# Attention stage: causal masks moved from TensorE to VectorE and GpSimd, one reciprocal for a batch, normalisation on ScalarE

**Profiler page.** One profiled execution on the slowest core, in us unless ns is written; L12 is line 12 of the kernel. 1 busy time (PEld: TensorE's weight loads), 2 busy tenths in 40 slices (PEclk: granted clock), 3 DMA queues, 4 the chain that ended last, 5 costly groups with the idle time before them and its releaser, 6 DMA issues. The chain is left out here.

```text
span 1814.0 us, 25387 instructions
## 1 busy us (share of the span) xinstructions
PE 1532.9 (85%) x9616; PEld 751.5 (41%) x9616; DVE 1334.1 (74%) x1798; ACT 931.6 (51%) x1188; POOL 184.7 (10%) x203
## 2 busy tenths in 40 slices
...
DMA packets 99085, 257.37 MB, mean 142 GB/s; under 512 B 13344, under 2 KB 38176, under 8 KB 95392
## 3 DMA queue, kind: packets, MB, share of 16 engines
...
## 5 line engine op out<-in xcount | busy, mean ns | idle before, releaser
L1560 PE MATMUL d_bank<-w_up_down,d_op 128*128 128x512 f16 x1152 | 250.1, 380 | 132.4 <-DVE d_op L1520 132.4
L864 PE MATMUL u_bank<-u_xp,w_up_down 128*128 128x512 f16 x1152 | 254.3, 384 | 19.0 <-ACT u_stage L1235 10.5
L864 PE MATMUL g_bank<-g_xp,g_w 128*128 128x512 f16 x1152 | 252.5, 381 | 20.5 <-DVE g_xp L1058 20.5
L581 ACT ACTIVATE a_pt<-a_sct 128x512 f32<-128x512 f32 x320 | 182.6, 595 | 135.8 <-PE a_sct L795 135.2
L1560 PEld LDWEIGHTS d_bank<-w_up_down,d_op 128*128 128x128 f16 x1152 | 113.0, 98 | 269.5 <-DVE d_op L1520 132.9
L663 DVE TENSOR_REDUCE a_mx<-a_sc 128x1 f32<-128x512 f32 (+2 forms) x384 | 178.0, 503 | 27.0 <-PE a_sc L771 25.6
L864 PEld LDWEIGHTS u_bank<-u_xp,w_up_down 128*128 128x128 f16 x1152 | 113.4, 99 | 159.6 <-ACT u_stage L1235 12.9
L864 PEld LDWEIGHTS g_bank<-g_xp,g_w 128*128 128x128 f16 x1152 | 113.1, 98 | 155.4 <-issue 23.3
L769 PE MATMUL a_sc<-a_ks,a_qs 96*128 96x512 f16 (+3 forms) x512 | 133.6, 303 | 14.9 <-DVE a_mx L663 11.1
L1033 ACT ACTIVATE g_stage<-g_bank 128x512 f32<-128x512 f32 x96 | 56.5, 596 | 157.2 <-PE g_bank L864 157.2
L1102 DVE TENSOR_REDUCE g_top<-g_stage 128x1 f32<-128x1536 f32 x32 | 56.1, 1753 | 109.4 <-ACT g_stage L1033 109.4
...
## 6 DMA issues: line engine op xcount, KB each, us to landing
...
```

The lines of the kernel that those rows point to most:

```text
L581: act.activation(pt[:, EXP_UNITS[e]], sct[(at(s_tfull, "exp", t, g, e) - 1) % 2][:], ACT.Exp, scale=EXP_SCALE).then_inc(s_exp, 1)
L864: last = pe.matmul(bank, left(a, c), right(z, c), start=n == 0, stop=n == 3 * chunks - 1)
L1560: last = pe.matmul(banks[st][:].rearrange("p (r n) -> p r n", r=C), op[:, c, a, j, cols], w[:, rows_of, z, ic % C, :], start=(c, j, a, z) ...
```

**Timings so far.**

| What | Value |
|---|---|
| median of 3 executions | 1814.8 us (1813.49 to 1816.1) |
| the profiled execution: its time, its span | 1815.75 us, 1814.0 us |
| TensorE matmul busy over the span | 1532.9 us, 85% |
| VectorE busy over the span | 1334.1 us, 74% |
| ScalarE busy over the span | 931.6 us, 51% |
| GpSimd busy over the span | 184.7 us, 10% |

**Task.**

```python
q, k = q * cos + _rotate_half(q) * sin, k * cos + _rotate_half(k) * sin
scores = jnp.einsum('bhsd,bhtd->bhst', q, k) * scale
causal = jnp.triu(jnp.ones((S, S), bool), k=1)
scores = jnp.where(causal[None, None], -jnp.inf, scores)
attn = jax.nn.softmax(scores, axis=-1)
out = jnp.einsum('bhst,bhtd->bhsd', attn, v)
...
x = x + _L0_xattn_ref(_layernorm(x), ctx_1024, ctx_1024, Wq, bq, Wk, bk, Wv, bv, Wo, bo)
x = x + _L0_ffn_ref(_layernorm(x), w_gate, w_up, w_down)
```

**Change tried.** The mask matmuls are gone. On the side of the maximum, one VectorE instruction adds a mask row by row and takes the maximum, block by block. On the transposed side GpSimd sets the masked exponentials to zero after ScalarE has written them, in a new step "cut" that the product with the values now waits for. The denominators of all four groups are gathered in one PSUM bank by matmuls against selector columns in place of ones; one reciprocal is taken for a batch after its last group, and a shuffle on VectorE spreads it for each group ahead of the multiplication. Both normalisations of rows move from VectorE to ScalarE, as scale and shift, with two more small steps on GpSimd. The high and low parts of the attention output have one buffer instead of two. TURN is a new order of the steps.

```diff
-        rden, att = sb("rden", [P, S], F32), sb("att", [P, S], F32)
-        aop = [sb(f"aop{k}", [P, 2, C, S], F16) for k in range(2)]
+        rden, att = sb("rden", [P, S], F32), sb("att", [P, C, S], F32)
+        spread = sb("spread", [P, S], F32)
+        aop = sb("aop", [P, 2, C, S], F16)
...
-        mask_s, mask_t = sb("mask_s", [P, P], BF16), sb("mask_t", [P, P], BF16)
-        ones = sb("ones", [P, D], F32)
+        ident16 = sb("ident16", [P, P], F16)
+        causal = sb("causal", [P, S], BF16)
+        sel = sb("sel", [P, HG, D], F32)
+        shift, shift2 = sb("shift", [P, 2, ST], F32), sb("shift2", [P, 2, ST], F32)
...
-                pool.memset(identb[:], 0.0).then_inc(s_const, 1)
-                pool.memset(mask_s[:], 0.0).then_inc(s_const, 1)
-                pool.memset(mask_t[:], 0.0).then_inc(s_const, 1)
-                pool.memset(ones[:], 1.0).then_inc(s_const, 1)
-                pool.wait_ge(s_const, 7)
-                for t in (ident, ident16, identb):
+                pool.memset(causal[:], 0.0).then_inc(s_const, 1)
+                pool.memset(sel[:], 0.0).then_inc(s_const, 1)
+                pool.wait_ge(s_const, 5)
+                for g in range(HG):
+                    pool.memset(sel[:, g, g * D // HG:(g + 1) * D // HG], 1.0).then_inc(s_const, 1)
+                for t in (ident, ident16):
                     pool.affine_select(out=t[:], in_=t[:], compare_op=ALU.not_equal, fill=1.0, base=0,
                                        pattern=[[-1, P]], channel_multiplier=1).then_inc(s_const, 1)
 
-                pool.affine_select(out=mask_s[:], in_=mask_s[:], compare_op=ALU.is_ge, fill=MASKED, base=0,
+                pool.affine_select(out=causal[:, S - P:], in_=causal[:, S - P:], compare_op=ALU.is_ge, fill=MASKED, base=0,
                                    pattern=[[-1, P]], channel_multiplier=1).then_inc(s_const, 1)
-                pool.affine_select(out=mask_t[:], in_=mask_t[:], compare_op=ALU.is_ge, fill=MASKED, base=0,
-                                   pattern=[[1, P]], channel_multiplier=-1).then_inc(s_const, 1)
+
 
...
                     if kind == "rstd":
                         after(pool, s_ln, "ln", t)
                         after(pool, s_xn, "norm", t - 1)
                         pool.tensor_scalar(rstd[:], mv[:, :, 1], EPS, None, ALU.add).then_inc(s_rstd, 1)
+                        pool.tensor_scalar(shift[:, 0], mv[:, :, 0], -1.0, None, ALU.mult).then_inc(s_rstd, 1)
+                        after(pool, s_rstd, "rstd", t, less=2)
+                        pool.tensor_tensor(rstd[:], rstd[:], power[:], ALU.pow).then_inc(s_rstd, 1)
                         after(pool, s_rstd, "rstd", t, less=1)
-                        pool.tensor_tensor(rstd[:], rstd[:], power[:], ALU.pow).then_inc(s_rstd, 1)
+                        pool.tensor_tensor(shift[:, 1], shift[:, 0], rstd[:], ALU.mult).then_inc(s_rstd, 1)
...
+                    elif kind == "cut":
+                        g, e = arg
+                        u = EXP_UNITS[e]
+                        starts = [col for _, _, col in heads_blocks(u // 5, True)[u % 5]]
+                        step = (starts + [P])[1]
+                        flat = pt[:].rearrange("p u c -> p (u c)")[:, u * S:u * S + len(starts) * step]
+                        diagonal = flat.rearrange("p (k c) -> p k c", c=step)[:, :, 0:P] if step > P else flat
+                        after(pool, s_exp, "ex", t, g, e)
+                        pool.affine_select(out=diagonal, in_=diagonal, compare_op=ALU.is_ge, fill=0.0, base=0,
+                                           pattern=[[0, 2]] * (len(starts) - 1) + [[1, P]], channel_multiplier=-1).then_inc(s_cut, 1)
...
                         pool.tensor_scalar(rstd2[:, st:st + 1], mv2[:, st, 1:2], EPS, None, ALU.add).then_inc(s_rstd2, 1)
+                        one = slice(st, st + 1)
+                        pool.tensor_scalar(shift2[:, 0, one], mv2[:, st, 0:1], -1.0, None, ALU.mult).then_inc(s_rstd2, 1)
+                        after(pool, s_rstd2, "rstd2", t, st, less=2)
+                        pool.tensor_tensor(rstd2[:, one], rstd2[:, one], power[:, 0:1], ALU.pow).then_inc(s_rstd2, 1)
                         after(pool, s_rstd2, "rstd2", t, st, less=1)
-                        pool.tensor_tensor(rstd2[:, st:st + 1], rstd2[:, st:st + 1], power[:, 0:1],
-                                           ALU.pow).then_inc(s_rstd2, 1)
+                        pool.tensor_tensor(shift2[:, 1, one], shift2[:, 0, one], rstd2[:, one], ALU.mult).then_inc(s_rstd2, 1)
 
...
+                    elif kind == "norm":
+                        after(act, s_rstd, "rstd", t)
+                        for st in range(ST):
+                            act.activation(xt[:, st], xt[:, st], ACT.Identity, bias=shift[:, 1, st:st + 1],
+                                           scale=rstd[:, st:st + 1]).then_inc(s_xn, 1)
...
                     elif kind == "pv_take":
                         g = arg[0]
                         after(act, s_pv, "pv", t, g, 2)
-                        after(act, s_aolo, "ao_low", *back(t, g, 1, HG))
-                        act.activation(att[:], ps_o[:], ACT.Copy).then_inc(s_pvread, 1)
-                        act.activation(rden[:], ps_d[:], ACT.Copy).then_inc(s_pvread, 1)
+                        after(act, s_aolo, "ao_low", t - 1, g)
+                        act.activation(att[:, g], ps_o[:], ACT.Copy).then_inc(s_pvread, 1)
                     elif kind == "ao_high":
                         g = arg[0]
-                        after(act, s_norm, "nrm", t, g)
-                        after(act, s_full, "out", t - 2, ST - 1)
-                        act.activation(aop[t % 2][:, 0, g], att[:], ACT.Identity,
-                                       bias=b_v[:, g:g + 1]).then_inc(s_aohi, 1)
+                        after(act, s_norm, "spread", t, g)
+                        after(act, s_full, "out", t - 1, ST - 1)
+                        act.activation(aop[:, 0, g], att[:, g], ACT.Identity, bias=b_v[:, g:g + 1]).then_inc(s_aohi, 1)
+                    elif kind == "nrm2":
+                        st = arg[0]
+                        after(act, s_rstd2, "rstd2", t, st)
+                        after(act, s_xn2out[st % 2], "xn2_store", *back(t, st, 2, ST))
+                        act.activation(xn[st % 2][:], res[st % 2][:], ACT.Identity, bias=shift2[:, 1, st:st + 1],
+                                       scale=rstd2[:, st:st + 1]).then_inc(s_xn2, 1)
...
-                    elif kind == "norm":
-                        after(dve, s_rstd, "rstd", t)
-                        after(dve, s_ln, "ln", t)
-                        for st in range(ST):
-                            dve.tensor_scalar(xt[:, st], xt[:, st], mv[:, st, 0:1], rstd[:, st:st + 1],
-                                              ALU.subtract, ALU.mult).then_inc(s_xn, 1)
...
-                        pair, unit = u // 5, heads_blocks(u // 5, False)[u % 5]
-                        if unit[0][1] == 1:
-                            last = dve.tensor_reduce(mx[:, 1, 2 * pair:2 * pair + 2],
-                                                     bank[:].rearrange("p (j t) -> p j t", j=2), AXX, ALU.max)
-                        else:
-                            for j, sbt, col in unit:
-                                last = dve.tensor_reduce(mx[:, sbt, j:j + 1],
-                                                         bank[:, col:col + (sbt + 1) * P], AXX, ALU.max)
+                        for j, sbt, col in heads_blocks(u // 5, False)[u % 5]:
+                            w = (sbt + 1) * P
+                            last = dve.tensor_tensor_reduce(bank[:, col:col + w], bank[:, col:col + w],
+                                                            causal[:, S - w:], 1.0, LOWEST, ALU.add, ALU.max,
+                                                            accum_out=mx[:, sbt, j:j + 1])
                         last.then_inc(s_sread, 1)
...
-                    elif kind == "nrm":
+                    elif kind == "inv":
+                        after(dve, s_pv, "pv", t, HG - 1, 2)
+                        after(dve, s_spread, "spread", t - 1, HG - 1)
+                        dve.reciprocal(rden[:], ps_d[:]).then_inc(s_inv, 1)
+                    elif kind == "spread":
                         g = arg[0]
+                        after(dve, s_inv, "inv", t)
+                        after(dve, s_norm, "spread", *back(t, g, 1, HG))
+                        dve.stream_shuffle(spread[:], rden[:], [g * D // HG] * D).then_inc(s_spread, 1)
+                        after(dve, s_spread, "spread", t, g)
                         after(dve, s_pvread, "pv_take", t, g)
-                        dve.reciprocal(rden[:], rden[:]).then_inc(s_norm, 1)
-                        after(dve, s_norm, "nrm", t, g, less=1)
-                        dve.tensor_tensor(att[:], att[:], rden[:], ALU.mult).then_inc(s_norm, 1)
```

(97 more changed lines are left out.)

13 lines of the change are left out of this document (6 added, 7 removed).

**Effect.** Run time went down by 1.6%.

The changed kernel takes 1784.58 us (median, 1784.31 to 1788.02) against 1815.45 us of the kernel before: 30.9 us less. The ratio is 0.9835, with a 95% interval of 0.9821 to 0.985. The profiled execution took 1784.62 us, its span is 1782.9 us.

What follows compares the result with a forecast made beforehand. The prediction took TensorE and VectorE, both nearly full in attention, as the bounds. TensorE's 59 us of masks, less perhaps 8 us in the drain and some friction, left about 48 us: 1,767 us, between 1,740 and 1,796.

Steps and rivals of the forecast that it cites:

- 8 us in the drain: End of attention: the last batch's output waits for one reciprocal and four shuffles in a row, perhaps 8 us.
- friction in the new order: Attention's new step order: some friction which, with the drain, cuts TensorE's 59 us to about 48 us.
- The main term: TensorE in attention: removing 1,024 mask matmuls saves about 59 us of a stage of some 820 us.
- a gain needs both engines relieved: Attention: TensorE busy 97.9 and VectorE 95.0 of 100 us, so both must be relieved, and the change does so.
- TensorE's term: Attention's mask matmuls: each costs its 0.06 us pitch, not its 0.22 us record; 1,024 make about 59 us.
- VectorE was to lose 45 to 95 us: VectorE in attention: reciprocals save 80 us, norms 47; shuffles add 23, the fused add and maximum 10 to 60.
- the 10 to 60 us allowed: VectorE's fused add and maximum: some 10 us more at the reduction's column rate, 60 with 0.1 us more per instruction.
- Both were to stay under 60%: GpSimd and ScalarE in attention: from 22 and 50 of 100 us busy, both stay under 60%; ScalarE gains about 22 us.
- the 130 us estimated: GpSimd in attention: selects add some 130 us; the product with the values waits for the select.
- The way to end slower that the prediction feared most: VectorE's fused add and maximum takes twice the reduction's time a column, 222 us more: some 1,910 us; slower overall 0.10.

**Why the prediction was right, and what was mis-sized.**

The prediction expected 1,767 us, between 1,740 and 1,796: 59 us of masks off TensorE, less 8 us in the drain and some 3 us of friction in the new order. Measured were 1784.6 us, a gain of 30.9 us instead of 48. The main term and its mechanism were right and the time lies in the range; the friction was put far too low.

**What made the kernel faster.** The main cause is that 1,024 mask matmuls left TensorE. Put back into the changed kernel as additions of zero they cost 32.2 us and bring it to 1816.8 us, level with the 1815.2 us of the kernel before. Taken out of the kernel before, with nothing else changed, they gave 24.4 us of their 59. VectorE was then 97 of 100 us busy, TensorE's wait for it rose from 10.7 to 23.3 us, and the granted clock, 1.00 in the kernel before, was 0.98 and cost 8.6 us between 200 and 650 us. So the prediction's premise that a gain needs both engines relieved was too strong: TensorE's relief alone gave most of the 30.9 us. That VectorE's relief is what gave the rest fits these numbers, but no run took that relief alone out of the changed kernel.

**TensorE's term, 59 us by the distance of starts behind a mask, was right.** In a steady batch of the kernel before TensorE is busy 92.37 us, of the changed kernel with one DMA load issued later, also at full clock, 84.84 us: 7.5 us, where an eighth of 59 is 7.4. How much of it reaches the time depends on what TensorE then waits for. The last product with the values ended 44.1 us earlier than before in the changed kernel as it stands, 58.8 us with the load issued later, and 66.6 us with VectorE relieved as well.

**The friction of the new order was mis-sized.** The prediction left some 3 us for it, and the place of one load alone cost 13.1 us. The new order issues the 1 MB load of the next context 1.2 us ahead of a small transfer of row maxima. Once a batch TensorE stood idle for it, 2.4 to 3.2 us in the steady batches, and came out of it with its granted clock at the lower level, 1.2 GHz, for some 3 us (0.65 in the mean of the 4.5 us behind one such wait). With the load issued behind that transfer the kernel took 1771.5 us against 1784.6 us, and the clock in steady batches was 1.00 again. Such a loss could not be read from the busy shares: it needed the new list of steps, read for what stands in the DMA queue in front of a transfer that TensorE waits for.

**VectorE was to lose 45 to 95 us; it lost 47, the low end.** One reciprocal a batch, the norms and the shuffles cost what their rows said. The fused add and maximum covers 248.7 us against 221.7 us of both reductions, 27 us more, inside the 10 to 60 us allowed. It is two instructions, but the accumulator's read of 139 ns overlaps the next one. The Trainium skill (VectorE: DVE Perf Modes, section Two Vector instructions with no wait between them) says that an op that also writes its accumulator is two instructions; the trace agrees, with 512 of each. Not foreseen were some 29 us on three rotary instructions that the diff doesn't touch (54.8 to 74.3, 49.1 to 53.5 and 44.8 to 50.0 us). They now run beside GpSimd instructions more often: the rotary add, which grew most, in 54 of 64 cases instead of 18, and it took 691 to 693 ns whenever it did not.

**VectorE was not what held the changed kernel back first, but it stood right behind.** With the shuffles cut to a sixteenth of their columns, some 17 us off VectorE, the changed kernel gained 5.1 us; with the load moved as well, the same cut gained 10.6 us, down to 1759.2 us (each against the kernel before in its own series; some 3 us of either gain came in the drain). With the load moved alone VectorE was 98.3 of 100 us busy. So the gain of 31 us is bounded by the late transfer first and by VectorE next.

**The drain, put at 8 us, cost 9.1 us.** From the last product with the values to the end of attention it took 28.5 us before and 37.6 us after, with TensorE idle 11.57 us for the one reciprocal and what follows it. The shuffles have a share in it: with the load moved, cutting them to 32 columns brought that idle time from 11.5 to 8.4 us. That the reciprocal is the rest is read from the trace; no run undid it alone.

**GpSimd and ScalarE had room, as expected.** Both were to stay under 60%, and in a stretch of 100 us within attention they were busy 50.5 and 57.5 us. GpSimd's selects, which set the masked exponentials to zero, took 137.9 us against the 130 us estimated; ScalarE gained 31.9 us instead of 22. Cutting each select to 4 columns changed the time by 1.7 us, though each still took 264 of 442 ns, so the run bounds the cost of their columns, not of their being there. The way to end slower that the prediction feared most, a fused add and maximum at half the rate and 222 us dearer, did not come.

**Open:** the stages behind attention, which the change doesn't touch, took 947.0 us before and 950.9 us after, in one profiled execution each. In the profiled executions of the six other kernels they took 949.3 to 953.6 us, and 951.5 us in the kernel before without its masks. So those 4 us do not look tied to the change; why the one execution of the kernel before was shorter stays open.
